# Layer 0's causal attention computed in blocks of 32 places, with the queries sorted by block

**Profile.** How to read it: one execution, slowest core, us unless ns; L and a number is a source line. 1 busy time by engine, 2 the same in 40 slices (tenths; PEclk the granted TensorE clock), 3 DMA queues, 4 the chain that set the end, 5 groups by cost and what they waited for, 6 DMA issues and landing times.

```text
span 2185.6 us, 28677 instructions
## 1 busy us (share of the span) xinstructions
PE 1737.4 (79%) x10554; PEld 1009.4 (46%) x10554; DVE 1386.9 (63%) x3116; ACT 928.4 (42%) x1615; POOL 786.1 (36%) x670
## 2 busy tenths in 40 slices
PE   7798888767897878866889778885679797799667
PEld 3476663222465655412254656541044565564114
DVE  5645457889635346788855434688975443457996
ACT  3443335354453333545535333344535343235453
POOL 2311115666212101566530210165930310115792
PEclk9979889787988889977889879897699788889678
DMA  5004402020001230202000313021100013212110
GB/s 189 1 1 120 116 14 85 18 93 19 10 1 57 86 101 6 91 16 92 15 10 1 96 31 114 26 86 48 55 15 1 1 40 96 85 34 78 58 64 10
DMA packets 96589, 113.62 MB, mean 52 GB/s; under 512 B 7616, under 2 KB 70848, under 8 KB 96192
## 3 DMA queue, kind: packets, MB, share of 16 engines
q1 hardware_dynamic: 94400, 107.59, 16.3%
q0 software_dynamic: 2048, 4.20, 0.6%
HBM read 88.82 MB, written 22.94 MB: 51 GB/s over the span
## 4 chain that ended last, share of the span: by engine, by line
PE 48%; DVE 20%; POOL 8%; ACT 7%; DMA 7%; issue 6%; SPq 4%; DVEq 0%; ACTq 0%; POOLq 0%
PE P L228 9%; DVE M L1934 6%; POOL M L2004 5%; PE P L1559 4%; PE P L1767 3%; PE P L899 3%; DMA W<-in_e 2%; PE P L1142 2%; DVE sm L495 2%; SPq L1382 2%; PE P L1147 2%; PE P L1158 2%; SPq L1383 2%; PE P L217 1%; PE P L2062 1%
## 5 line engine op out<-in xcount | busy, mean ns | idle before, releaser
L1934 DVE TENSOR_TENSOR_SCAN M<-P,M 128x512 f32<-128x512 f32 x384 | 448.6, 1208 | 34.0 <-POOL M L2004 24.0
L1767 PE MATMUL P<-M,wt 32*32 32x512 f32 x3072 | 274.2, 785 | 158.8 <-DVE M L1934 102.6
L1848 ACT ACTIVATE P<-M,negA 128x512 f32<-128x512 f32 x384 | 264.3, 691 | 246.7 <-DVE M L1934 218.2
L228 PEld LDWEIGHTS P<-wt,M 128*128 128x128 f32 x2176 | 281.0, 196 | 114.6 <-issue 38.4
L228 PE MATMUL P<-wt,M 128*128 128x128 f32 x2176 | 294.9, 282 | 23.4 <-DVE M L1264 9.4
L2004 POOL TENSOR_TENSOR M<-M 128x512 f32<-128x512 f32 x192 | 239.6, 1278 | 162.9 <-DMA M<-du 103.3
L2004 POOL TENSOR_TENSOR M<-W,M 128x512 f32<-128x512 f32 x192 | 241.3, 1289 | 37.5 <-PE P L1767 37.4
L1767 PEld LDWEIGHTS P<-M,wt 32*32 32x32 f32 x3072 | 40.0, 116 | 342.9 <-DVE M L1934 242.0
L209 POOL TENSOR_TENSOR st<-st,wt 128x4 f32<-128x4 f32 x64 | 84.6, 1322 | 303.7 <-DVE st L192 302.6
L1559 PE MATMUL P<-M,wt 128*128 128x512 f32 x256 | 137.8, 620 | 12.8 <-ACT M L1608 12.8
L1656 DVE TENSOR_TENSOR M<-M,P 128x512 f32<-128x512 f32 x128 | 86.9, 682 | 84.5 <-PE P L1567 84.0
(11 more groups left out here) (333 smaller groups left out, 3338.9 us busy)
## 6 DMA issues: line engine op xcount, KB each, us to landing
W<-in_e SPq DMA_DIRECT2D x152, 192.0 KB, 2.5
M<-dt SPq DMA_DIRECT2D x64, 256.0 KB, 4.9
M<-xs SPq DMA_DIRECT2D x32, 256.0 KB, 4.4
ys<-M SPq DMA_DIRECT2D x32, 256.0 KB, 2.3
M<-du SPq DMA_DIRECT2D x32, 256.0 KB, 4.8
W<-du SPq DMA_DIRECT2D x32, 256.0 KB, 5.5
W<-xh SPq DMA_DIRECT2D x16, 256.0 KB
xs<-zero SPq DMA_DIRECT2D x2, 1216.0 KB, 8.5
```

Of the source, the lines that this page charges most:

```text
L228: m = e.matmul(out[:, tok(j)], h[:, tok(j)], wgt, start=first and j == 0, stop=last, skip_group_check=True)
L1767: m = e.matmul(t["sums"][i // 2][to:to + 32, :], part("WC", c)[r, r], scan[r, :], start=c == 0, stop=c == 5, tile_position=(32 * i, to))
L1848: e.activation(t["aa"][n % 2][:, :], t["dtr"][i][:, :], EXP, scale=negA[:, c:c + 1]).then_inc(ACT.s, ACT.mark(b, "a3", "aa", n))
L1934: e.tensor_tensor_scan(bb[:, :], t["aa"][n % 2][:, :], bb[:, :], 0.0, MUL, ADD).then_inc(DVE.s, DVE.mark(b, "a3", "scan", n))
```

**Timings so far.**

- measured, median of 3 (lowest to highest): 2183.69 us (2180.85 to 2196.82)
- profiled execution: its own time, its span: 2187.35 us, 2185.6 us
- PE busy: 1737.4 us (79%)
- DVE busy: 1386.9 us (63%)
- ACT busy: 928.4 us (42%)
- POOL busy: 786.1 us (36%)
- mean granted TensorE clock: 0.861

**Computes.**

```python
# 16 heads of 8, W = 128
for start in range(0, S, W):
    end = min(start + W, S)
    ws = end - start
    wq = q[:, :, start:end, :]
    wk = k[:, :, :end, :]
    wv = v[:, :, :end, :]
    scores = jnp.einsum('bhqd,bhkd->bhqk', wq, wk) * scale
    mask = jnp.triu(jnp.ones((ws, end), dtype=bool), k=1)
    scores = jnp.where(mask[None, None], neg, scores)
    attn = jax.nn.softmax(scores, axis=-1)
    outs.append(jnp.einsum('bhqk,bhkd->bhqd', attn, wv))
```

**Patch.** The 128 places of a window are cut into 4 blocks of 32, and the 512 queries are laid out by block first and window second, so that a group of 128 columns holds one block of all four windows. The keys are laid out by block, then head, then place. For a block of queries only the key blocks up to its own are computed, in both forms of the scores: the widths are 128, 256, 384 and 512 columns for each group of four heads, where all were 512. Narrow groups share one PSUM bank, one maximum and one exp, so there are 11 maxima and 12 exps where there were 16 of each. The mask is added only to the 32 columns for each head, or the 128 for each group, that lie on the diagonal. The values matmuls take one key block of four heads at a time, two side by side instead of four, and accumulate over four blocks. The values themselves are made by four matmuls from a copy of x in which each block of 32 is repeated for the four heads (a new ScalarE copy, "xk"), and are masked to their head by one VectorE product. GpSimd clears 1024 columns for them instead of 512. The list of turns is new from end to end. Cut to its core:

```diff
+        A0_QUERY = [(3, (0,)), (2, (0,)), (3, (1,)), (2, (1,)), (1, (0, 1)), (3, (2,)), (2, (2,)), (3, (3,)), (2, (3,)),
+                    (1, (2, 3)), (0, (0, 1, 2, 3))]
+        A0_KEY = [(k, gs) for s in range(2) for k, gs in ((0, (2 * s,)), (0, (2 * s + 1,)), (1, (2 * s,)), (1, (2 * s + 1,)),
+                                                          (2, (2 * s, 2 * s + 1)), (3, (2 * s, 2 * s + 1)))]
+
+        def by_place(ap):
+            return ap.rearrange("p (w a r) -> p a w r", w=4, a=4)
+
+        def in_blocks(ap):
+            return ap.rearrange("p (a w r) -> p a w r", w=4, a=4)
+
         def a0_tiles(b):
             L = lanes[b % 2]
-            va = L.T[2].rearrange("p (a g i c) -> p a g i c", a=2, g=2, c=32)
+            va = L.M[:, 2 * T:4 * T].rearrange("p (k g i c) -> p k g i c", k=4, g=4, c=16)
             negm = L.sm[:, 64:128].rearrange("p (w h) -> p w h", w=4)
...
+        def a0_keys(kst, ks, g):
+
+            return (kst[g][:, :].rearrange("p (k h r) -> p k h r", k=4, h=4),
+                    ks.bitcast(f32)[:, tok(g)].rearrange("p (k r) -> p k r", k=4).unsqueeze(2).to_broadcast([128, 4, 4, 32]),
+                    wv("hms")[:, 4 * g:4 * g + 4].unsqueeze(1).unsqueeze(3).to_broadcast([128, 4, 4, 32]))
...
             def by_query(n):
-                g, j, bank = n // 4, n % 4, P[n % 2 if n < 4 else n % 4]
-                e.matmul(bank[:, :], qst[g][:, tok(j)], kst[g][:, :], start=True, stop=False)
-                e.matmul(v3(bank[:, :], 4), identb[:, :], mqb[:, :].unsqueeze(1).to_broadcast([128, 4, 128]),
-                         start=False, stop=True).then_inc(PE.s, PE.mark(b, "a0", "score", n))
-
-            def by_key(h):
-                g, i, bank = h // 4, h % 4, P[h % 2]
-                e.matmul(bank[:, :], kst[g][:, tok(i)], qst[g][:, :], start=True, stop=False)
-                e.matmul(v3(bank[:, :], 4), mqb[:, :], identb[:, :].unsqueeze(1).to_broadcast([128, 4, 128]),
-                         start=False, stop=True).then_inc(PE.s, PE.mark(b, "a0", "less", h))
-
-            def values(g):
-                for i in range(4):
-                    r = slice(32 * i, 32 * i + 32)
-                    m = e.matmul(P[2 + g // 2][r, :], va[:, g // 2, g % 2, i, :], pT[4 * (g % 2) + i][:, :],
-                                 start=g % 2 == 0, stop=g % 2 == 1, tile_position=(0, 32 * i))
-                m.then_inc(PE.s, PE.mark(b, "a0", "values", g))
+                a, gs = A0_QUERY[n]
+                bank, width = P[n % 2 if n < 4 else n % 4], 128 * (a + 1)
+                for i, g in enumerate(gs):
+                    e.matmul(bank[:, i * width:i * width + width].rearrange("p (h k r) -> p h k r", h=4, r=32),
+                             qst[g][:, tok(a)], kst[g][:, 0:width].rearrange("p (k h r) -> p h k r", h=4, r=32),
+                             start=i == 0, stop=False, skip_group_check=True)
+                heads = 4 * len(gs)
+                e.matmul(bank[:, 0:width * len(gs)].rearrange("p (h k) -> p h k", h=heads)[:, :, 32 * a:32 * a + 32],
+                         identb[:, :], mqb[:, 0:32].unsqueeze(1).to_broadcast([128, heads, 32]),
+                         start=False, stop=True, skip_group_check=True).then_inc(PE.s, PE.mark(b, "a0", "score", n))
+
+            def by_key(m):
+                k, gs = A0_KEY[m]
+                bank, width = P[m % 2], 512 - 128 * k
+                for i, g in enumerate(gs):
+                    e.matmul(bank[:, i * width:i * width + width], kst[g][:, tok(k)], qst[g][:, 128 * k:512],
+                             start=i == 0, stop=False, skip_group_check=True)
+                n = len(gs)
+                at = bank[:, 0:width * n].rearrange("p (g c) -> p g c", g=n)[:, :, 0:128]
+                e.matmul(at.rearrange("p g (w r) -> p g w r", r=32), identb[:, :],
+                         mqb[:, 32:64].unsqueeze(1).unsqueeze(1).to_broadcast([128, n, 4, 32]),
+                         start=False, stop=True, skip_group_check=True).then_inc(PE.s, PE.mark(b, "a0", "less", m))
+
+            def values(s, k):
+                for i in range(2):
+                    m = 6 * s + (2 * k + i if k < 2 else k + 2)
+                    at = 0 if k < 2 else i * (512 - 128 * k)
+                    v = e.matmul(P[2 + s][64 * i:64 * i + 64, 128 * k:512], va[:, k, 2 * s + i, :, :].rearrange(
+                        "p h c -> p (h c)"), pT[m % 8][:, at:at + 512 - 128 * k], start=k == 0, stop=k == 3,
+                        tile_position=(0, 64 * i), skip_group_check=True)
+                v.then_inc(PE.s, PE.mark(b, "a0", "values", s, k))
...
-            e.matmul(P[2][:, :], wv("a0q"), xn[:, :], start=True, stop=True).then_inc(PE.s, PE.mark(b, "a0", "q"))
-            e.matmul(P[3][:, 0:128], xn[:, 0:128], wv("a0v"), start=True, stop=True).then_inc(
-                PE.s, PE.mark(b, "a0", "v"))
+            e.matmul(in_blocks(P[2][:, :]), wv("a0q"), by_place(xn[:, :]), start=True, stop=True).then_inc(
+                PE.s, PE.mark(b, "a0", "q"))
+            yield
+            w.wait_ge(ACT.s, ACT.of(b, "a0", "xk"))
+            for k in range(4):
+                m = e.matmul(P[3][:, tok(k)], q[:, tok(k)], wv("a0v"), start=True, stop=True)
+            m.then_inc(PE.s, PE.mark(b, "a0", "v"))
...
-            for n in range(16):
+            for n, (a, gs) in enumerate(A0_QUERY):
...
+            then = {2: (0, 0, 1), 4: (0, 1, 3), 5: (0, 2, 4), 6: (0, 3, 5), 8: (1, 0, 7), 10: (1, 1, 9), 11: (1, 2, 10)}
+            for m, (k, gs) in enumerate(A0_KEY):
+                yield
+                w.wait_ge(ACT.s, ACT.of(b, "a0", "negmT", gs[-1]))
+                if m > 1:
+                    w.wait_ge(ACT.s, ACT.of(b, "a0", "exp", m - 2))
+                by_key(m)
+                if m in then:
+                    s, k, x = then[m]
+                    yield
+                    w.wait_ge(ACT.s, ACT.of(b, "a0", "exp", x))
+                    w.wait_ge(DVE.s, DVE.of(b, "a0", "v"))
+                    values(s, k)
+            yield from turned(0, oA)
+            yield
+            w.wait_ge(ACT.s, ACT.of(b, "a0", "exp", 11))
+            values(1, 3)
+            yield from turned(1, oB)
...
+            w.wait_ge(ACT.s, ACT.of(b, "a0", "xn"))
+            e.activation(q[:, :].rearrange("p (k h r) -> p k h r", k=4, h=4),
+                         xn[:, 0:128].rearrange("p (k r) -> p k r", k=4).unsqueeze(2).to_broadcast([128, 4, 4, 32]),
+                         COPY).then_inc(ACT.s, ACT.mark(b, "a0", "xk"))
...
+                    yield from highest(m + 1)
+                n = len(gs) * (512 - 128 * k)
+                yield
+                w.wait_ge(PE.s, PE.of(b, "a0", "less", m))
+                if m > 7:
+                    w.wait_ge(PE.s, PE.of(b, "a0", "values", 0, (m - 8) // 2))
+                e.activation(pT[m % 8][:, 0:n], P[m % 2][:, 0:n], EXP).then_inc(ACT.s, ACT.mark(b, "a0", "exp", m))
...
-            for g in range(2):
-                e.tensor_copy(va[:, :, g, :, 16 * g:16 * g + 8],
-                              P[3][:, 0:128].rearrange("p (a g i c) -> p a g i c", a=2, g=2, c=8)[:, :, g]).then_inc(
-                    DVE.s, DVE.mark(b, "a0", "v"))
-            for n in range(16):
-                g, j, bank = n // 4, n % 4, P[n % 2 if n < 4 else n % 4]
+            e.tensor_tensor(va[:, :, :, :, 0:8].rearrange("p k g h c -> p (k g) h c"),
+                            P[3][:, :].rearrange("p (a h c) -> p a h c", a=16, h=4),
+                            wv("own")[:, :].unsqueeze(1).unsqueeze(3).to_broadcast([128, 16, 4, 8]), MUL).then_inc(
+                DVE.s, DVE.mark(b, "a0", "v"))
+            for n, (a, gs) in enumerate(A0_QUERY):
+                bank, heads = P[n % 2 if n < 4 else n % 4], 4 * len(gs)
                 yield
                 w.wait_ge(PE.s, PE.of(b, "a0", "score", n))
-                e.tensor_reduce(negm[:, j, 4 * g:4 * g + 4], v3(bank[:, :], 4), AX, MAX, negate=True).then_inc(
-                    DVE.s, DVE.mark(b, "a0", "max", n))
+                e.tensor_reduce(negm[:, a, 4 * gs[0]:4 * gs[0] + heads],
+                                bank[:, 0:32 * (a + 1) * heads].rearrange("p (h k) -> p h k", h=heads), AX, MAX,
+                                negate=True).then_inc(DVE.s, DVE.mark(b, "a0", "max", n))
...
-            e.memset(L.T[2][:, :], 0.0).then_inc(POOL.s, POOL.mark(b, "a0", "zeros"))
+            e.memset(L.M[:, 2 * T:4 * T], 0.0).then_inc(POOL.s, POOL.mark(b, "a0", "zeros"))
             yield
             w.wait_ge(POOL.s, POOL.of(b, "a0", "zeros"))
-            for g in range(2):
-                e.memset(va[:, :, g, :, 16 * g + 8:16 * g + 9], 1.0).then_inc(POOL.s, POOL.mark(b, "a0", "ones"))
+            w.wait_ge(w_in[0], 16)
+            own = wv("own").unsqueeze(1).to_broadcast([128, 16, 4])
+            e.tensor_tensor(va[:, :, :, :, 8].rearrange("p k g h -> p (k g) h"), own, own, MUL).then_inc(
+                POOL.s, POOL.mark(b, "a0", "ones"))
...
```

(94 more changed lines are left out.)

**Outcome.** The edit saved 1.5% of the run time.

The changed kernel takes 2153.10 us (median of four runs, 2148.30 to 2166.42); the kernel before 2187.26 us. The ratio is 0.9848, with a 95% interval of 0.9813 to 0.9882: 34 us, or 1.5%, faster. The profiled executions are 39.1 us apart in their spans (2185.6 and 2146.5 us).

The account below looks back on a forecast made before the run. Layer 0's attention was taken as bound by VectorE, then TensorE: 3.5 and about 3 us saved, less 0.7 and 0.55, net about 5 per sequence, 40 for eight, 36 kept: 2183.7 - 36 = 2148 us, range 2110 to 2178.

Parts of the forecast that it names:

- The first half: Layer 0's attention, the part with the maxima on VectorE: 9.6 us fall to about 6.1, 3.5 us less for each sequence.
- The second half: Layer 0's attention, the part with scores by key, exps and values: TensorE sets the pace, about 3 us gained for each sequence.
- TensorE is the limit: Later part of layer 0's attention: TensorE busy 19.38 of 20 us at full clock, ScalarE 12.26.
- scores and masks: TensorE, later part of layer 0's attention: from 7.4 us to 3.2 together for each sequence.
- The values matmuls, two side by side instead of four: TensorE, later part of layer 0's attention: 5/8 of the columns in twice the rounds, 5.0 us for 4.0.
- ScalarE's own work: Exps in the later part of layer 0's attention: some 6.3 us plus copies, about level with TensorE's 8.2.
- The masks: TensorE, later part of layer 0's attention: a quarter of the mask work remains, 0.9 us for each sequence.
- What stands against it: Layer 0's attention: three more 128-column matmuls for the values, about 0.7 us, and 0.55 us more GpSimd clearing before the norm.
- About 5 us for each sequence: Net gain in layer 0's attention after the added costs; 40 us for eight sequences.
- 36 us of 40 gained: Whole kernel: some gain is lost where the other lane's scan or feed-forward sets the pace, so 36 us are kept.
- A new list of turns fixes another interleaving: Strongest slower case: later-layer steps held behind the wrong lane, 50 us against 36 saved, 2198 us; slower by over 1%: 0.10.

**Why the prediction was right, and where its steps were off.**

**The main cause.** The kernel is 34 us (1.5%) faster mainly because layer 0's attention of each sequence has fewer columns to work off on VectorE, ScalarE and TensorE, and is a shorter chain. Two numbers show it. Two kernels with the same steps in the same order on every engine, that differ in the widths alone, are 22.8 us apart (2177.3 and 2200.0 us); layer 0's attention accounts for it, with 47 us less when the time of both lanes is added. With the sequences run one after another, so that nothing is interleaved, the attention of a sequence is 6.7 us shorter (48.1 and 41.4 us at the same granted clock). Two more fit it and don't prove it. In the traces of the two kernels the attention of layer 0 takes 83 us less, both lanes added, where the whole takes 78 us less; but four sequences have 79 of the 83, so part of that is interleaving. And with either half of the attention put back to full width the kernel took 2188.2 and 2183.8 us; but those kernels also had to have their lists of turns converted, which alone can cost 26 us.

**The first half: maxima from 9.6 to about 6.1 us.** Right. With nothing beside it the stretch of the maxima went from 8.8 to 5.4 us; 3.4 us were saved where 3.5 were forecast. The matmuls ahead of it gave another 0.4 us that the forecast didn't count.

**The second half: about 3 us less, because TensorE has less to do.** The sum is right (3.2 us measured), the terms are not, so that is partly luck. That TensorE is the limit was read from a stretch in which one lane's second half ran beside the other's first. For a sequence alone the chain of waits goes back and forth between TensorE and ScalarE. On it, scores and masks gave 2.4 us (5.9 to 3.5) where 4.2 were forecast. The values matmuls, two side by side instead of four, were put at 1.0 us more; they take 1.08 + 0.87 + 0.58 + 0.37 = 2.9 us for half the heads, 5.8 us in all. That is 1.8 us more than before (5.82 for 4.06), and they are the largest line of this attention on the chain after. What made up for both is ScalarE: the exps on the chain fell from 4.7 to 2.8 us, and two of its four copies of the maxima left the chain, 1.2 us. Some transposes of the result moved into the stretch, 0.6 us. (ScalarE's own work was well forecast: 6.3 us of exps for each sequence, said and measured.) The masks came out as said, 0.07 us for 128 columns. The Trainium skill ("TensorEngine Tiling (Array Packing)", "Theoretical Speedup") puts the gain from running small matmuls side by side at up to two times where the small dimension is 64 and up to four where it is 32. The trace agrees with the factor of two between them: two matmuls of 512 columns side by side took 1.08 us, four took 1.00 us.

**What stands against it: 0.7 us for the values' own matmuls and 0.55 us on GpSimd.** Both too high for a sequence by itself, where neither is on the chain of waits. The way from the start of the norm to the end of the values' preparation took 0.3 us longer there (12.3 for 12.0), and that is VectorE's product that masks the values to their heads, 0.61 us where two copies took 0.28 us together, a term the forecast didn't have. The wider clear costs 0.42 us more (973 ns for 549). With two lanes, clears and the filling of ones are now in some sequences on the chain of waits, where they never were: 0.52 + 0.90 + 0.59 us in a row ahead of the last sequence's norm.

**About 5 us for each sequence, 36 us of 40 gained.** The total is right: 34 us by the medians, 39 by the profiled spans. It is right because two misses cancel. A sequence by itself gained more than forecast: 3.4 and 3.2 us and the 0.4 ahead of them, less 0.3, are 6.7 us. And much less of the sum shows than the 36 of 40 us allowed for. Eight times 6.7 is 54 us, and 34 show. The step that failed is adding up eight sequences as if they ran one after another. Two lanes run side by side, four sequences on each, so by an estimate from the 6.7 us each lane ends 27 us sooner; the measured 34 are 7 more, which no run assigns. The pair that differs in the widths alone bears this out: 47 us less when both lanes are added, 22.8 us less in the whole.

**"A new list of turns fixes another interleaving" as the way to be slower.** The mechanism is real, at about half the size of the 50 us feared, and the later layers did shift (layer 1's attention 20 us longer, layer 2's feed-forward 26 us shorter, both lanes together), but they cancelled. The code of before with 122 of 6078 places of its lists changed, all in or about layer 0's attention, took 2211.8 us, 26 us (1.3%) more than in its own order. The new attention with the old order converted to its steps took 2198.1 us, the old one with the new order converted 2217.7 us. So a list that doesn't fit costs nearly as much as the whole change brings.

**What stays open.** How much of the 34 us is columns and how much is that the new list fits its code better than the old one fitted its own. The pair in one order puts the columns at 22.8 us, in an order made for neither. The remaining 11 us are not assigned, as far as one may subtract so. They hold the narrow groups put together (11 maxima for 16, 12 exps for 16) and the fit of the list, and no run parts these. Nothing tells whether another list of before, as good as could be found, would be faster.

**What to carry to other kernels.**

Price such a cut by stage: what the waited-for engine does per column, plus its fixed cost for each instruction, on a sequence that runs alone. Then add up along one stream, not over all: with two streams side by side the pair that differed in the widths alone gained 47 us over both, and 22.8 us in the whole. A sum can be right with wrong terms, so compare term by term on the chain of waits. Where the order on the engines is a fixed list, a change to the code and a change to the list must be measured together: a list with 2% of its places changed cost 26 us, where code and list together gained 34, so an experiment that only carries a list over needs a control that does nothing but carry it. To judge the code apart from the list, run the streams one after another, at like granted clocks, or compare two widths in one list.

**What the hardware showed beyond that.**

The same code was granted different clocks in different sequences, and for one layer of one sequence that was worth up to 6 us. With the sequences one after another, layer 1's attention came out 6.1 us shorter for the last sequence with the same 156 matmuls, 47.8 us for 53.9. Its mean granted clock was 0.71, for 0.59 in the old kernel, after a layer 0 attention with 28.8 us of matmuls for 36.8. But the lighter layer before it is not needed for that: in the old kernel itself layer 1's attention took 47.8 us at 0.71 in sequence 1.

In layer 0's attention the clock went both ways. The old kernel stacked the queries of the last sequence on the 1.2 GHz level (0.43 us for 512 columns), 2.3 us longer than on the 2.4 GHz level (0.23 us) on which sequence 4 ran. The new kernel stacked them on the 2.4 GHz level, but had the lower one in parts of three other sequences, which took 2.9 to 3.2 us longer. What decides between the levels for a sequence wasn't tried; a single sequence's times can be compared only at like clocks.

The Trainium skill ("TensorE: Matmul & The Clock Gate", Part 1) says that a gate passes more or fewer of the clock's pulses by how busy TensorE has been of late. The one-by-one runs, in which TensorE is busy for 61% of the span, are granted 0.71 on average, against 0.86 with two lanes and 79%, which agrees. In the two-lane kernel no help from the clock shows: the mean went from 0.861 to 0.851.
